# A language-model tower on one core: expert second-layer weights read in place, first and last parts rearranged

### What does this kernel compute?

```python
# experts
for e in range(E):
    h = relu(xf @ w1[e] + b1[e]) @ w2[e] + b2[e]
    y = layernorm(xf + h, gamma[e], beta[e])
    w = sum(where(idx == e, gates, 0.0))
    out = out + w[:, None] * y
...
# last part, on the normalised rows
h = gelu(einsum('bct,st->bcs', x, tril(W1)) + b1)
out = einsum('bct,st->bcs', h, tril(W2)) + b2
```

### Which lines change?

Experts: the copy of the second layer's matrix and rows into the ring is gone. TensorE and DVE load the tile's expert number into a register and address `down_t` in the resident array by it. GpSimd's add of the bias row is gone; DVE adds the gathered rows to the product and then, in a second operation, the bias row. The load of `hrows` is cut into six pieces at later tiles, and the first-layer matrices of the first three tiles are loaded as soon as the tiles' experts are known.

First part: the weight transposes stand behind the token loop, and DVE's copies of them behind the attention loop; ScalarE counts 56 sequences in place of 40, DVE the rest; in the slot search the product with the row number goes to GpSimd.

Last part: the statistics of all but the last two sequences are computed before the state-space layer ends; ScalarE normalises two of the four columns' blocks of each step.

```diff
@@ experts, SyncE
             def expert_weights(m, r, k):
-                e = sp.value_load(tile_ei[0:1, bass.ds(k, 1)], min_val=0, max_val=E - 1)
+                e = sp.value_load(tile_ei[0:1, k:k + 1], min_val=0, max_val=E - 1)
                 wait_past(sp, "f_relu", 2 * (k - 3))
                 sp.dma_start(up_w[:, r:r + 1, :].bitcast(F32), up_t[:, bass.ds(e, 1), :]).then_inc(S[f"ring{r}"], 16)
-                wait_past(sp, "f_y", k - 3)
-                sp.dma_start(down_w[:, r:r + 1, :], down_t[:, bass.ds(e, 1), :]).then_inc(S[f"ld_d{r}"], 16)
...
+                if k in H_LOADS:
+                    a, b = (NTILE * (H_LOADS.index(k) + x) // len(H_LOADS) for x in range(2))
+                    sp.dma_start(hrows[:, a:b, :], hd.rearrange("(n p) d -> p n d", p=P)[:, a:b, :]).then_inc(S["ld_h"], 16)
...
-            rolling(sp, expert_sp, NX, 4, 4)
+            for k in range(NX + 4):
+                expert_sp(k // 4, k % 4, lambda lag: lag <= k < NX + lag)
@@ experts, GpSimd
-                    g.tensor_tensor(xb[:, k % 2].rearrange("p (j d) -> p j d", d=D), xg[:, k % 4],
-                                    down_w[:, k % 4, F:F + D].unsqueeze(1).to_broadcast([P, 2, D]), ALU.add).then_inc(S["f_xb"], 1)
@@ experts, TensorE
+        def expert_part(e, lo, n):
+
+            return down_t[:, bass.ds(e, 1), lo:lo + n].rearrange("p a w -> p (a w)")
...
             def down(t, s, count):
                 pe.wait_ge(S["f_relu"], 2 * t + 2)
-                pe.wait_ge(S[f"ld_d{s}"], 16 * (count + 1))
-                wait_past(pe, "n_sum", t - 1)
+                e = pe.value_load(tile_ei[0:1, bass.ds(t, 1)], min_val=0, max_val=E - 1)
+                wait_past(pe, "f_xb", t - 1)
                 for j in range(2):
                     for ft in range(FT):
                         last = mm(bank[4 + s % 2][:, j * D:(j + 1) * D], hid[:, s % 2, ft, j * P:(j + 1) * P],
-                                  down_w[:, s, ft * D:(ft + 1) * D], start=(ft == 0), stop=(ft == FT - 1))
+                                  expert_part(e, ft * D, D), start=(ft == 0), stop=(ft == FT - 1))
@@ experts, DVE (gamma and beta rows read through expert_part in the same way)
+                    e = dve.value_load(tile_ei[0:1, bass.ds(k - 2, 1)], min_val=0, max_val=E - 1)
+                    v.tensor_tensor(pre[:, s], bank[4 + s][:, 0:N2], xg[:, q].rearrange("p j d -> p (j d)"), ALU.add).then_inc(S["f_xb"], 1)
                     dve.wait_ge(S["f_xb"], k - 1)
-                    v.tensor_tensor(pre[:, s], bank[4 + s][:, 0:N2], xb[:, s], ALU.add).then_inc(S["n_sum"], 1)
+                    v.tensor_tensor(pre[:, s].rearrange("p (j d) -> p j d", d=D), pre[:, s].rearrange("p (j d) -> p j d", d=D),
+                                    down_t[:, bass.ds(e, 1), F:F + D].to_broadcast([P, 2, D]), ALU.add).then_inc(S["n_sum"], 1)
@@ slot search: GpSimd takes the product from DVE
+            for c in range(NTILE // 2):
+                o, n = 4 * (c % 2), 2 * c
+                pool.wait_ge(S["x_hit"], c + 1)
+                wait_past(pool, "x_hotu", c - 1)
+                g.tensor_tensor(hi_row[:, o:o + 4, :].rearrange("p (s n) w -> p s n w", s=TOPK), hi_hot[:, o:o + 4, :].rearrange("p (s n) w -> p s n w", s=TOPK),
+                                row_id[:, n:n + 2].unsqueeze(1).unsqueeze(3).to_broadcast([P, TOPK, 2, NSL]), ALU.mult).then_inc(S["x_hotp"], 1)
@@ last part, ScalarE
+                if valid(0):
+                    act.wait_ge(S["f_nb"], 1 if isinstance(k, int) else 2)
+                    wait_past(act, "m_xt", k - 1)
+                    for c in range(TD // 2, TD):
+                        n = TD * k + c
+                        last = a.activation(xn[:, r % 2, c, :], h3[:, bass.ds(n * P, P)], ACT.Identity, bias=h3_s[:, 1, bass.ds(n, 1)],
+                                            scale=h3_s[:, 4, bass.ds(n, 1)])
+                    last.then_inc(S["m_xa"], 1)
@@ last part, DVE
-                    for c in range(TD):
+                    for c in range(TD // 2):
@@ counting
-        COUNT_DVE = B // 2 - 12
+        COUNT_DVE = B // 2 - 4
```

More of the change, by code:

```diff
@@ L74, in lm_tower @@
         up_w = early.enter_context(nc.sbuf_tensor("up_w", [P, 4, W12], F32R, side="right"))
-        down_w = early.enter_context(nc.sbuf_tensor("down_w", [P, 4, W3], F32, side="right"))
+        rows_w = early.enter_context(nc.sbuf_tensor("rows_w", [P, 4 * W3], F32, side="right"))
         region = [early.enter_context(nc.sbuf_tensor("early", [P, REGION - 4 * N2 - 4 * (W12 + W3)], F32, side="right"))]
@@ L170, in lm_tower @@
         rstd_h = take([V, 4, GA])
-        spare = down_w[0:V, :, :].rearrange("v q w -> v (q w)")[:, 0:7 * GA * D].rearrange("v (q j d) -> v q j d", q=7, j=GA)
+        spare = rows_w[0:V, 0:7 * GA * D].rearrange("v (q j d) -> v q j d", q=7, j=GA)
         h1rows, crows = spare[:, 0:4], spare[:, 4:7]
@@ L205, in lm_tower @@
         hi_hot = take([P, HOT, NSL])
-        hi_row = up_w[:, 0, 0:HOT * NSL].rearrange("p (q w) -> p q w", w=NSL)
+        hi_row = up_w[:, 3, 0:HOT * NSL].rearrange("p (q w) -> p q w", w=NSL)
         count256 = sb("count256", [P, RR // N2])
@@ L221, in lm_tower @@
         xg = take([P, 4, 2, D])
-        xb = take([P, 2, N2])
         pre = take([P, 2, N2])
@@ L296, in lm_tower @@
         fin = take([P, 4, TD, D])
-        names = """cut_ok ld_att ld_w1 w1_cut ld_ffn ld_rout ld_h const_ok zero_ok tok_ld tok_r tok_b tok_used dchain e_var
-            e_sd e_ln e_pe e_cp e_tanh e_exp e_cnt e_cnta e_den e_rden w_tr w_trc at_w at_num at_h at_c at_sq at_ss at_sd at_rs at_x at_t at_s r_lg r_gd r_ge row_st0 row_st1 x_mask x_cnt x_hot x_hit x_hotu x_slot ring0 ring1 ring2
-            ring3 ld_d0 ld_d1 ld_d2 ld_d3 ga0 ga1 ga2 ga3 st0 st1 st2 st3 f_tr n_hi n_lo f_up f_relu f_dn f_xb n_sum n_bn
+        names = """cut_ok m_xa f_nb f_tail f_pw x_hit x_tile x_hotp ld_att ld_w1 w1_cut ld_ffn ld_rout ld_h const_ok zero_ok tok_ld tok_r tok_b tok_used dchain e_var
+            e_sd e_ln e_pe e_cp e_tanh e_exp e_cnt e_cnta e_den e_rden w_tr w_trc at_w at_num at_h at_c at_sq at_ss at_sd at_rs at_x at_t at_s r_lg r_gd r_ge row_st0 row_st1 x_mask x_cnt x_hot x_hotu x_slot ring0 ring1 ring2
+            ring3 ga0 ga1 ga2 ga3 st0 st1 st2 st3 f_tr n_hi n_lo f_up f_relu f_dn f_xb n_sum n_bn
             n_var n_sd f_ug f_y g_ha n_rs g_x g_tx g_cx s_raw s_v s_e s_l s_dt f_st f_sdm m_xn m_xt m_xtc m_1 m_gel
@@ L404, in _ @@
                     sp.dma_start(xd.rearrange("(b v) d -> v b d", v=V)[:, (k - 1) * GA:k * GA, :], xrows[:, p]).then_inc(S[f"row_st{p}"], 16)
+            H_LOADS = (10, 14, 18, 22, 26, 30)
             def expert_weights(m, r, k):
-                e = sp.value_load(tile_ei[0:1, bass.ds(k, 1)], min_val=0, max_val=E - 1)
+                e = sp.value_load(tile_ei[0:1, k:k + 1], min_val=0, max_val=E - 1)
                 wait_past(sp, "f_relu", 2 * (k - 3))
                 sp.dma_start(up_w[:, r:r + 1, :].bitcast(F32), up_t[:, bass.ds(e, 1), :]).then_inc(S[f"ring{r}"], 16)
-                wait_past(sp, "f_y", k - 3)
-                sp.dma_start(down_w[:, r:r + 1, :], down_t[:, bass.ds(e, 1), :]).then_inc(S[f"ld_d{r}"], 16)
             def expert_sp(m, r, valid):
                 k = 4 * m + r
+                if isinstance(m, int) and k == 3:
+                    sp.wait_ge(S["x_slot"], 1)
                 if valid(0):
                     expert_weights(m, r, k)
[L417 to L420, removed]
+                if k in H_LOADS:
+                    a, b = (NTILE * (H_LOADS.index(k) + x) // len(H_LOADS) for x in range(2))
+                    sp.dma_start(hrows[:, a:b, :], hd.rearrange("(n p) d -> p n d", p=P)[:, a:b, :]).then_inc(S["ld_h"], 16)
                 if valid(4):
@@ L427, in _ @@
             sp.wait_ge(S["w1_cut"], 2)
-            sp.wait_ge(S["x_slot"], 1)
+            sp.wait_ge(S["x_tile"], 1)
             for q in range(4):
                 sp.wait_ge(S[f"row_st{q}"], ROWS_BEFORE[q])
-            rolling(sp, expert_sp, NX, 4, 4)
+            for k in range(NX + 4):
+                expert_sp(k // 4, k % 4, lambda lag: lag <= k < NX + lag)
             def combine_sp(m, r, valid):
@@ L526, in _ @@
             pool.wait_ge(S["x_slot"], 1)
[L527 to L537, removed]
-                    g.tensor_tensor(xb[:, k % 2].rearrange("p (j d) -> p j d", d=D), xg[:, k % 4],
-                                    down_w[:, k % 4, F:F + D].unsqueeze(1).to_broadcast([P, 2, D]), ALU.add).then_inc(S["f_xb"], 1)
+            for i in range(NX):
+                wait_past(pool, "f_tr", i - 3)
+                wait_past(pool, "f_xb", i - 3)
+                for j in range(2):
+                    gather(xg[:, i % 4, j, :], xd, slot_row[:, 2 * i + j:2 * i + j + 1], f"ga{i % 4}")
             for q in range(4):
@@ L637, in mlp_pool @@
                 k = 4 * m + r
+                if isinstance(k, int) and k == 2:
+                    pool.wait_ge(S["f_tail"], 1)
```

(125 more changed lines are left out.)

### What did one profiled run look like?

The page is one execution under the profiler, slowest core; times in us unless marked ns, Lnnn a source line. Parts: engine busy times, 40 slices in busy tenths (PEclk is TensorE's granted clock), DMA queues, the critical chain, the costliest instruction groups (busy, mean ns, idle before and its releaser), DMA issues. The chain is left out here.

```text
span 1134.3 us, 27379 instructions
## 1 busy us (share of the span) xinstructions
PE 960.1 (85%) x6319; PEld 840.8 (74%) x6319; DVE 966.2 (85%) x2670; ACT 656.7 (58%) x1886; POOL 842.3 (74%) x1179
## 2 busy tenths in 40 slices
PE   7593679999713259999999999999999999995897
PEld 4153569999612248899999999999999999984665
DVE  7987837777667769999999999999999999996997
ACT  6451045555312246777777777777777777773443
POOL 5471067777377728999999999999999999994453
PEclk9999999999955559999999999999999999996999
DMA  8121098999534410000000000000000000000333
GB/s 229 37 86 41 3 346 324 333 342 327 211 100 127 130 48 22 19 20 18 18 16 18 18 18 18 18 19 17 19 18 18 18 18 18 18 15 1 93 94 109
DMA packets 85745, 95.31 MB, mean 84 GB/s; under 512 B 9346, under 2 KB 70700, under 8 KB 85708
## 3 DMA queue, kind: packets, MB, share of 16 engines
q1 hardware_dynamic: 80908, 85.05, 23.0%
q0 software_dynamic: 4800, 9.84, 3.4%
HBM read 25.37 MB, written 24.90 MB: 44 GB/s over the span
## 5 line engine op out<-in xcount | busy, mean ns | idle before, releaser
L1465 DVE SCALAR_TENSOR_TENSOR late<-bank,tap_col,late 128x255 f32<-128x255 f32 (+2 forms) x384 | 154.9, 473 | 0.0
L521 POOL DMA_INDIRECT early<-xd,slot_row x82 | 79.4, 968 | 69.5 <-DVE slot_row L1319 50.6
L1455 DVE SCALAR_TENSOR_TENSOR late<-bank,tap_col,late 128x255 f32<-128x255 f32 (+2 forms) x192 | 92.2, 480 | 9.4 <-ACT late L1109 4.8
L521 POOL DMA_INDIRECT early<-yd,pos_u x68 | 64.7, 951 | 30.4 <-issue 15.5
L600 POOL TENSOR_TENSOR late<-late 128x512 f32<-128x512 f32 x64 | 81.6, 1275 | 6.5 <-DVE late L1510 3.5
L747 PE MATMUL bank<-down_w,early 128*128 128x128 f32 x656 | 79.7, 275 | 0.0
L642 POOL TENSOR_TENSOR late<-arena,trib_bc 128x512 f32<-128x512 f32 x32 | 42.2, 1322 | 50.4 <-DVE late L1552 47.6
L1029 ACT ACTIVATE early<-bank,up_w 128x256 f32<-128x256 f32 x164 | 68.7, 473 | 17.8 <-PE bank L737 17.8
L772 PE MATMUL bank<-ident,early 128*128 128x128 f32 x34 | 15.2, 448 | 72.5 <-ACT xT L1052 54.6
L747 PEld LDWEIGHTS bank<-down_w,early 128*128 128x128 f32 x656 | 76.5, 192 | 0.0
L612 POOL TENSOR_TENSOR late<-late 128x512 f32<-128x512 f32 x64 | 66.7, 1043 | 8.0 <-DVE late L1432 5.1
(11 more groups left out here) (293 smaller groups left out, 3401.0 us busy)
## 6 DMA issues: line engine op xcount, KB each, us to landing
up_w<-arena SPq DMA_DIRECT2D x41, 514.0 KB
down_w<-arena SPq DMA_DIRECT2D x41, 448.0 KB, 4.5
out<-late SPq DMA_DIRECT2D x32, 256.0 KB, 2.3
rows_r<-sd SPq DMA_DIRECT2D x64, 102.0 KB
yd<-early SPq DMA_DIRECT2D x41, 128.0 KB, 4.0
sd<-up_w SPq DMA_DIRECT2D x34, 128.0 KB
late<-late SPq DMA_DIRECT2D x64, 64.0 KB, 1.9
hd<-down_w SPq DMA_DIRECT2D x16, 136.0 KB
```

The costliest lines, as they stand in the source:

```text
L521: g.indirect_dma_start(out=dst, out_offset=None, in_=src, in_offset=bass.IndirectOffsetOnAxis(ap=rows, axis=0)).then_inc(S[sem], 16)
L1455: v.scalar_tensor_tensor(out=acc[:, s, 2, j:T], in0=P_BC[:, 0:T - j], scalar=tap_col[:, 2, TAPS - 1 - j:TAPS - j], in1=acc[:, s, 2, j:T], ...
L1465: v.scalar_tensor_tensor(out=acc[:, s, n, j:T], in0=P_X[:, n * T:(n + 1) * T - j], scalar=tap_col[:, n, TAPS - 1 - j:TAPS - j], in1=acc[:, ...
```

### What were the times without the change?

| | |
|---|---|
| time, median of 3 | 1132.24 us |
| the profiled execution | 1136.05 us |
| its span | 1134.3 us |
| PE busy | 960.1 us (85%) |
| DVE busy | 966.2 us (85%) |
| POOL busy | 842.3 us (74%) |
| ACT busy | 656.7 us (58%) |
| DMA `up_w<-arena` | x41, 514.0 KB each |
| DMA `down_w<-arena` | x41, 448.0 KB each |
| TensorE clock granted, 165 to 290 us | 1.00 |

### Faster or slower?

New time over old: 1.0448, so slower.

The changed kernel takes 1184.26 us (median of 4 runs, 1180.05 to 1186.55) against 1133.14 us of the kernel before, measured beside it: a ratio of 1.0448, 95% interval 1.0412 to 1.0484. It is slower by 51 us; 1116 us was forecast.

The account below looks back on a forecast made before the run. The prediction took TensorE to bound the experts, and DVE the slot search and the last part. It summed 1132.2 + 3 - 7 - 5 - 3 - 4 = 1116 us, between 1101 and 1132.

Parts of the forecast that it names:

- The experts 3 us longer, net: Experts: at most about 3 us of TensorE idle freed, against DVE's added work; net 3 us longer.
- The strongest opposite way named: Experts: register loads stall TensorE and DVE, 4.3 us a tile in place of 3.7, ending at 1138 us; slower 0.10.
- Register loads and operands addressed by a register cost up to 0.2 us each: Experts: two register loads and five register-addressed operands on DVE; such addresses priced from the last part, up to 0.2 us each.
- DVE probably becomes the bound, at 3.5 to 4.0 us a tile: Experts: with the second add, loads and register operands, DVE goes from 2.7 to 3.5 to 4.0 us a tile.
- Halving the weight traffic frees at most about 3 us: Experts: less weight traffic frees only what TensorE idles, about 3 us over the 41 tiles and at their start.
- The slot search gains 7 us, because GpSimd takes one of DVE's three operations: Slot search before the experts: DVE's 1.54 us a round falls to about 1.15 us, 17 times; 7 us less.
- The weight transposes and the counting save 4 us: First part: weight transposes moved behind the token loop, with counting moved to ScalarE, save 4 us.
- The last part gains 5 us by its pace and 3 us by earlier statistics: Last part: two normalisations to ScalarE, 2.66 to 2.5 us a tile, 5 us less; most statistics computed earlier, 3 us.

### Why was the prediction wrong?

The main cause: in the kernel before, GpSimd read the gathered rows (adding the bias row) soon after they had landed, which freed one of four gather buffers before the matmuls of its tile. The change gives that read to DVE, behind the second layer. The buffer stays taken about two tiles longer, and the next pair of gathers, 2.2 us of issue and 1.9 to 2.9 us to land, no longer hides behind TensorE's work: between 165 and 340 us the gathers waited at least 77.9 us for DVE's add, where before none did, and TensorE's transposes 49.3 us for the gathers. The experts went from 161.4 to 226.1 us. Holding the buffers to that point in the kernel before, with nothing else of the change, brought 1192.9 us against 1133.7 and 219.5 us of experts; giving the add back to GpSimd in the changed kernel, with the matrices still read in place, brought 1112.7 us and 157.2 us of experts; leaving the add on DVE with eight gather buffers in place of four brought 1140.8 us and 185.9 us of experts.

- "The experts 3 us longer, net": this step failed, by 62 us. It priced the moved add only by the time that it takes on DVE, 0.4 us, and never asked what its position releases: the semaphore that frees a gather buffer has the same name in both versions, but another engine now raises it, at another place. The strongest opposite way named, register loads that stall both engines, had the direction (1138 us) but neither the mechanism nor the size (1184 us).
- "Register loads and operands addressed by a register cost up to 0.2 us each": in sum priced too high. With the loads and registers left out, so that every tile read expert 0's second layer, the changed kernel took 1166.0 us in one run, 18 us less, of which 15 us lie in the experts: under 0.4 us a tile for three loads and all operands, where five operands on DVE at 0.2 us would alone be 1.0 us. A single register load could cost more than 0.2 us: DVE's first add stood 0.18 to 0.58 us behind the operation before it, and directly behind it without the loads. With GpSimd's add put back, so that the buffers are not held and DVE has one add, TensorE's load and register operands leave a tile at 3.7 us, against 3.8 in the kernel before. The 16 matmuls of the second layer take 1.95 us in both.
- "DVE probably becomes the bound, at 3.5 to 4.0 us a tile": as the bound by itself it showed only with the holding taken away, and the pace was too low. With eight gather buffers the whole change took 1140.8 us, TensorE waited for DVE, and a tile took 4.3 us. That is 28.7 us of experts more than with GpSimd's add; so the transfer of that add, with its register load, would have cost more than forecast even with buffers enough.
- "Halving the weight traffic frees at most about 3 us": right in size. With GpSimd's add put back, the experts were 4.2 us shorter than before (157.2 against 161.4) at a DMA share of 0.72 against 0.95. The load of `hrows` in pieces and the earlier first weights are in these 4.2 us too; no run separates them. The DMA engines were busy, but TensorE set the pace.
- "The slot search gains 7 us, because GpSimd takes one of DVE's three operations": nothing came of it. Before, a round of DVE was 0.69, 0.49 and 0.50 us, 1.54 us in all with their overlaps. The timeline of the changed kernel, two rounds:

```profile
119.28 0.68 DVE L1339 TENSOR_TENSOR x_lo<-early 128x512 fp32r<-128x512 f32 x1
119.44 1.11 POOL L533 TENSOR_TENSOR up_w<-early 128x328 fp32r<-128x328 f32 x1 [0.44 <-DVE early L1336]
119.88 1.02 DVE L1336 TENSOR_TENSOR early<-early 128x328 f32<-128x328 f32 x1
...
120.83 0.68 DVE L1339 TENSOR_TENSOR x_hi<-early 128x512 fp32r<-128x512 f32 x1
120.99 1.12 POOL L533 TENSOR_TENSOR up_w<-early 128x328 fp32r<-128x328 f32 x1 [0.43 <-DVE early L1336]
121.43 1.03 DVE L1336 TENSOR_TENSOR early<-early 128x328 f32<-128x328 f32 x1
```

  The round is still 1.55 us: DVE's comparison of 328 columns, 0.49 us before, takes 1.02 us while GpSimd's product runs, and starts a little under half a microsecond into it. The first comparison of the search, at 104.90 us and with no product beside it, took 0.50 us in this kernel as well. The Trainium skill, page "SBUF — State Buffer", section "Who interferes with whom", says that a DVE instruction with two SBUF inputs contends with a GpSimd instruction that reads SBUF, over a port pair that is an exclusive lock. The trace agrees as far as it goes: the comparison ends 0.35 us after GpSimd's product. No run changed the product alone.
- "The weight transposes and the counting save 4 us": the experts' first transposes came 7.1 us earlier. The slot search began 6.0 us earlier (104.9 against 110.9 us) and gave its result 5.8 us earlier (132.6 against 138.4 us), and the first gathers needed 1.4 us less from there to reach TensorE. So this term was too low by about 2 us, the one for the search too high by all of its 7, and the sum of the two, 11 us, too high by 4.
- "The last part gains 5 us by its pace and 3 us by earlier statistics": too low. It gained 7.5 us, and its start came 6.1 us earlier after the first convolution, 13.6 us together. The timeline of the changed kernel shows the 124-column statistics computed inside the state-space layer, ahead of the last sequence's end:

```profile
1087.87 0.44 DVE L1459 TENSOR_TENSOR late<-h_bns 128x124 f32<-128x124 f32 x1
1088.23 0.38 DVE L1460 TENSOR_TENSOR late<-h_bns 128x124 f32<-128x124 f32 x1
...
1091.05 0.61 DVE L1569 SCALAR_TENSOR_TENSOR arena<-bank,late 128x128 f32<-128x128 f32 x2 [1.30 <-PE bank L908]
```

  Before, six operations of up to 1.45 us each, together from 1035.9 to 1041.2 us, stood behind the last sequence's end, with a reciprocal of 0.95 us after them. The pace of the 32 steps went from 2.59 to 2.32 us (the additions of the last part start from 1050.4 to 1130.7 us before, from 1102.5 to 1174.4 after).

Outside the experts the forecast was 19 us of gain (7, 5, 3 and 4) and 20.9 were measured, though the parts were not those foreseen: that the two sums agree is luck.

What stays open: TensorE's granted clock in the experts was 0.86 to 1.00 in stretches of 25 us between 165 and 340 us, against 1.00 before (165 to 290 us), with stretches at 0.50 (the 1.2 GHz level) behind its waits: TensorE waited 2.7 us for a gather until 274.0 us, the granted clock was 0.50 from 276.5 to 278.0 us, and the second layer's 16 matmuls there took 2.82 us in place of 1.95. By the mean durations of its instructions between 165 and 265 us (first layer 319 and 307 ns against 291 and 279, second layer 280 against 275, transposes 308 against 284) this is an estimated 0.5 us a tile, at most 19 of the 64.7 us. With GpSimd's add put back, and with eight gather buffers, the granted clock was 1.00 again in every stretch from 165 to 290 us, so it came with the waits for the gathers, but no run separates the two. Nor does any run separate DVE's second add from its register load where buffers are enough, and the runs without register reads and with the old kernel's buffers held are one execution each: their 18 and 59 us stand against a spread of 6.5 us in the four runs of the changed kernel.

### What carries over to other kernels?

When an operation moves to another engine or a later place, list what its completion releases, above all the buffer that it reads: the last reader sets the length of the ring. Add up the circle (last read, issue, landing, the steps up to the next last read), divide by the tiles that it spans, and compare with the busiest engine's time for a tile; here 10.8 us over two tiles against 3.5 us a tile. A one-line change to the old kernel that only lengthens the wait shows this for the price of one run. And an engine that is busy for three quarters can still be the bound: with eight gather buffers DVE was busy for 74% of the time (18.50 of 25 us), TensorE waited for it, and it did not wait for TensorE.

### What did the runs show of the hardware?

A gather of 128 rows by GpSimd took 0.95 us to issue, and in three tiles in a row of the changed kernel the transposes started 2.2, 2.9 and 1.9 us after the issue of the second of a pair had ended (250.25 to 252.42, 255.08 to 257.95, 260.32 to 262.17 us), with the DMA engines half idle. The Trainium skill, page "DMA: Bandwidth & Descriptors", section "Anatomy of one DMA — SWDGE (gpsimd) path", states a fixed cost of about 2.0 us for each DMA issued from GpSimd. Counted from the end of the issue the trace is near it, from 0.15 us less to 0.9 us more; the issue itself, 0.95 us, comes on top, and the interval also holds the wait's release on TensorE.

An operand of a DVE instruction addressed by a register in the resident array cost next to nothing in its duration: between 165 and 265 us the gamma operation takes 349 ns with a register and 339 ns without, the beta operation 348 ns in both (the changed kernel with and without its register reads). The idle time between the two pairs of operations is 0.11 us without the register and 0.22 us with it.
